# Filling of a fused state-space and expert kernel: group 0's steps earlier in the order, the input weights on a semaphore of their own, w1 split on ACT and POOL, and R of two image pairs on two row tiles

### What does this kernel compute?

```python
x = x + conv(ln(x), ...)                     # x: 32 images of 16 x 16 tokens, 64 channels, float32
#   xbcdt = u @ W_in                         # V (128), B (16), C (16), dt (8)
#   dA = softplus(dt + dt_bias) * -exp(A_log)
#   KV = einsum('bls,blhp->bhsp', B, V * dA) # one per image
#   y = einsum('bls,bhsp->blhp', C, KV) + V * D
#   out = (layernorm(y) * gamma + beta) @ W_out
t = tokens(x)
#   logits = ln(t) @ Wg + bg; the two largest, softmax over them -> w_dense
#   for e in range(8):
#       out += w_dense[:, e] * (gelu(ln(t) @ W1[e] + b1[e]) @ W2[e] + b2[e])
x = t + ffn(ln(t), ...)
```

### What does the change do?

In the filling, all engines take group 0's steps ahead of what other groups and the constants need. The four loads of the input projection's weights come first and have a semaphore of their own, and the split of these weights leaves `prepare_weights`. The load of x is cut in four, the last half of the tokens behind the experts' weights. The scaling and splitting of w1 moves from DVE to ACT (scaling and high part) and POOL (low part), in two halves. `rg_of` no longer runs pair by pair over all 128 rows: it takes 64 rows of `wc_t` and `kg` for each pair, alternately on the upper and the lower row tile, in one call with the waits of both.

```diff
+        X_LOADS = ((0, 1), (1, 2), (2, 4), (4, GROUPS))
...
         def _(sp):
-            for n, (g, end) in enumerate(((0, 1), (1, 2), (2, GROUPS))):
+            def load_x(n):
+                g, end = X_LOADS[n]
                 sp.dma_start(by_image(x1[:, g * TILES * C:end * TILES * C]),
                              x_v[:, g * IMAGES:end * IMAGES]).then_inc(x_in[n], 16)
+            load_x(0)
+            load_x(1)
             sp.dma_start(b1_r[:, :], b1.rearrange("e (c p) -> (e c) p", p=P)).then_inc(b1_loaded, 16)
+            sp.wait_ge(vbd_loaded, 16 * 4)
+            load_x(2)
             sp.wait_ge(conv_loaded, N_CONV)
...
                 rows = slice(half * C, (half + 1) * C)
+                sp.dma_start(w1_2[rows, :].rearrange("p (e h) -> p e h", e=EXPERTS),
+                             W1.rearrange("e d h -> d e h")).then_inc(w1_loaded, 16)
+            for half in range(2):
+                rows = slice(half * C, (half + 1) * C)
                 sp.dma_start(wg2[rows, :], Wg).then_inc(ffn_loaded, 16)
-                sp.dma_start(w1_2[rows, :].rearrange("p (e h) -> p e h", e=EXPERTS),
-                             W1.rearrange("e d h -> d e h")).then_inc(ffn_loaded, 16)
+            sp.dma_start(bg_b[:, :], bg.unsqueeze(0).to_broadcast([P, EXPERTS])).then_inc(ffn_loaded, 16)
             sp.dma_start(w2_s[:, :, :].rearrange("p (e c) d -> p e c d", c=HALVES),
                          W2.rearrange("e (c p) d -> p e c d", p=P)).then_inc(ffn_loaded, 16)
-            sp.dma_start(bg_b[:, :], bg.unsqueeze(0).to_broadcast([P, EXPERTS])).then_inc(ffn_loaded, 16)
             for k in range(2):
...
                              allow_slow_non_contiguous=True).then_inc(b2_loaded, 16)
+            load_x(3)
             def store_gates(g):
...
+            def low_w1(part):
+                cols = slice(part * EXPERTS * HIDDEN // 2, (part + 1) * EXPERTS * HIDDEN // 2)
+                pool.wait_ge(w1_high, part + 1)
+                ins = pool.tensor_tensor(w1_lo[:, cols], w1_2[:, cols], w1_hi[:, cols], ALU.subtract)
+                if part == 1:
+                    ins.then_inc(w_split_lo, 1)
             def fill():
                 scales_in(0)
+                low_half(0)
                 scales_in(1)
-                low_half(0)
                 low_half(1)
+                add_bw(0)
                 scales_in(2)
-                add_bw(0)
+                low_half(2)
+                low_w1(0)
+                scales_in(3)
+                finish_mix(0)
+                low_half(3)
+                scales(0)
+                low_w1(1)
                 add_bw(1)
-                low_half(2)
                 add_bw(2)
-                scales_in(3)
-                low_half(3)
-                finish_mix(0)
                 add_bw(3)
-                scales(0)
             def turn(g):
...
         def _(act):
+            for rows in (slice(0, C), slice(C, P)):
+                act.dma_start(w_vbd[rows, 0:D_INNER + D_STATE],
+                              W_in[:, 0:D_INNER + D_STATE]).then_inc(vbd_loaded, 16)
+                act.dma_start(w_vbd[rows, D_INNER + D_STATE:VBD],
+                              W_in[:, D_INNER + 2 * D_STATE:]).then_inc(vbd_loaded, 16)
             small = [
...
                 ins.then_inc(prep_act, 1)
-                act.activation(neg_a[:, :], a_log[:, :], ACT.Exp).then_inc(prep_act, 1)
+            def exp_a_log():
+                act.wait_ge(conv_loaded, N_CONV)
+                act.activation(neg_a[:, :], a_log[:, :], ACT.Exp).then_inc(exp_a, 1)
+            def scale_w1(part):
+                cols = slice(part * EXPERTS * HIDDEN // 2, (part + 1) * EXPERTS * HIDDEN // 2)
+                if part == 0:
+                    act.wait_ge(w1_loaded, 32)
+                act.activation(w1_2[:, cols], w1_2[:, cols], ACT.Copy, scale=WSCALE).then_inc(w1_scaled, 1)
+                act.wait_ge(w1_scaled, part + 1)
+                act.copy(w1_hi[:, cols], w1_2[:, cols]).then_inc(w1_high, 1)
             def copy_ut(g):
...
             def copy_kg(g):
...
                 if g > 0:
-                    act.wait_ge(S["rg_psum"], 2 * g)
+                    act.wait_ge(S["rg_psum"], g)
                 act.copy(kg[:, :], kg_p[:, 0:RG]).then_inc(S["kg_sbuf"], 1)
             def squares(g, b):
...
             def fill():
                 copy_ut(0)
+                for part in range(3):
+                    copy_vbd(0, part)
+                exp_a_log()
+                softplus(0)
+                copy_ut(1)
                 prepare_weights()
                 for part in range(3):
-                    copy_vbd(0, part)
-                copy_ut(1)
-                softplus(0)
+                    copy_vbd(1, part)
                 copy_rg_const()
                 copy_b1()
-                for part in range(3):
-                    copy_vbd(1, part)
-                copy_ut(2)
-                softplus(1)
                 copy_kvt(0)
                 copy_kg(0)
+                softplus(1)
+                scale_w1(0)
+                scale_w1(1)
+                copy_ut(2)
+                for b in range(IMAGES):
+                    squares(0, b)
                 for part in range(3):
                     copy_vbd(2, part)
+                copy_kvt(1)
+                copy_kg(1)
+                copy_ut(3)
                 softplus(2)
...
                 for b in range(IMAGES):
-                    squares(0, b)
-                copy_kvt(1)
-                copy_kg(1)
-                copy_ut(3)
+                    squares(1, b)
                 flip_out(0)
-                for b in range(IMAGES):
-                    squares(1, b)
                 tanh_of(0)
             def turn(g):
...
             def transposes(g):
                 pe.wait_ge(S["us_ready"], g + 1)
-                if g in (1, 2):
-                    pe.wait_ge(S["ut_sbuf"], g)
+                if g == 1:
+                    pe.wait_ge(S["ut_sbuf"], 1)
+                if g == 2:
+                    pe.wait_ge(S["rg_sum"], 1)
                 if g == 3:
...
-            def rg_of(g, pair):
-                if pair == 0:
-                    pe.wait_ge(S["kg_sbuf"], g + 1)
-                elif g < 2:
+            def rg_of(g):
+                pe.wait_ge(S["kg_sbuf"], g + 1)
+                if g == 0:
+                    pe.wait_ge(S["ut_sbuf"], 2)
+                elif g == 1:
                     pe.wait_ge(S["ut_sbuf"], 3)
...
                     pe.wait_ge(S["wdt_sbuf"], g - 1)
-                for b in range(2 * pair, 2 * pair + 2):
-                    ins = pe.matmul(rg_p[:, pair, b % 2 * RG:(b % 2 + 1) * RG], wc_t[:, b, :], kg[:, :],
-                                    start=(b % 2 == 0), stop=True, skip_group_check=True)
+                for j in range(2):
+                    for pair in range(2):
+                        rows = slice(pair * C, (pair + 1) * C)
+                        ins = pe.matmul(rg_p[:, pair, j * RG:(j + 1) * RG], wc_t[rows, 2 * pair + j, :], kg[rows, :],
+                                        start=(j == 0), stop=True, skip_group_check=True)
                 ins.then_inc(S["rg_psum"], 1)
             def y_of(g, b):
...
             def fill():
                 transposes(0)
-                prepare_weights()
                 for part in range(3):
                     vbd_of(0, part)
+                prepare_weights()
                 transposes(1)
-                prepare_rg_const()
                 for part in range(3):
                     vbd_of(1, part)
-                transposes(2)
+                prepare_rg_const()
                 kv_of(0)
                 kg_of(0)
-                rg_of(0, 0)
-                rg_of(0, 1)
+                rg_of(0)
+                transposes(2)
+                for b in range(IMAGES):
+                    y_of(0, b)
                 for part in range(3):
                     vbd_of(2, part)
-                for b in range(IMAGES):
-                    y_of(0, b)
                 kv_of(1)
                 kg_of(1)
-                rg_of(1, 0)
-                rg_of(1, 1)
+                rg_of(1)
                 transposes(3)
-                flip(0)
                 for b in range(IMAGES):
                     y_of(1, b)
+                flip(0)
                 pe.wait_ge(w_split, 1)
                 logits_of(0)
+                pe.wait_ge(w_split_lo, 1)
                 pe.wait_ge(prep_act, PREP_B1_S)
...
                     if p == 2 and has(b):
-                        rg_of(b, 0)
+                        rg_of(b)
                     if p >= 4 and has(b):
...
                             vbd_of(c, 2)
-                    if p == 2 and has(b):
-                        rg_of(b, 1)
                     if p == 3 and has(a):
...
             def stats_in(g):
-                if g < len(x_in):
-                    dve.wait_ge(x_in[g], 16)
+                for n, (at, end) in enumerate(X_LOADS):
```

(50 more changed lines are left out.)

### What does the profiler show before the change?

One profiled execution on the slowest core, in us unless ns is written; L12 is line 12 of the kernel. 1 busy time (PEld: TensorE's weight loads), 2 busy tenths in 40 slices (PEclk: granted clock), 3 DMA queues, 4 the chain that ended last, 5 costly groups with the idle time before them and its releaser, 6 DMA issues.

```text
span 334.1 us, 6281 instructions
## 1 busy us (share of the span) xinstructions
PE 287.8 (86%) x2116; PEld 123.9 (37%) x2116; DVE 234.9 (70%) x717; ACT 211.8 (63%) x420; POOL 160.9 (48%) x131
## 2 busy tenths in 40 slices
PE   0275450989999999999999999999999999989993
PEld 0264440643334333434344434443344333323331
DVE  4689767648885979698969896969594646732234
ACT  0162431878786968696868777976657667656650
POOL 4463163061487129841995099507730673243060
PEclk9995856779999999999999999999999999999999
DMA  7580000017127201720182016301540156117111
GB/s 209 117 132 2 0 1 0 3 33 184 40 60 168 33 17 37 188 49 0 58 183 52 1 47 171 73 2 37 151 102 0 37 122 133 32 39 182 37 33 31
DMA packets 47264, 23.37 MB, mean 70 GB/s; under 512 B 6896, under 2 KB 46464, under 8 KB 47232
## 3 DMA queue, kind: packets, MB, share of 16 engines
q1 hardware_dynamic: 46032, 22.84, 28.6%
q10 hardware_dynamic: 1200, 0.13, 0.3%
HBM read 20.59 MB, written 2.36 MB: 69 GB/s over the span
## 4 chain that ended last, share of the span: by engine, by line
PE 76%; DVE 7%; ACT 3%; issue 2%; POOL 1%; DVEq 0%
PE bank L768 34%; PE bank L754 25%; PE bank L712 4%; PE bank L725 4%; PE bank L672 2%; PE bank L741 1%; PE bank L699 1%; PE bank L691 1%; DVE hw L1118 1%; PE bank L781 1%; DVE wd L1121 1%; PE bank L804 1%; DVE out_s L1140 1%; ACT sq L515 1%; ACT h L547 1%
## 5 line engine op out<-in xcount | busy, mean ns | idle before, releaser
L547 ACT ACTIVATE h<-bank,b_c 128x1024 f32<-128x1024 f32 x128 | 135.8, 1112 | 44.4 <-PE bank L754 43.7
L768 PE MATMUL bank<-h,w_s 128*64 128x512 f32 x512 | 123.5, 604 | 0.0
L1131 DVE SCALAR_TENSOR_TENSOR wy<-bank,b_c,gb 128x512 f32<-128x512 f32 x64 | 47.5, 746 | 51.1 <-PE bank L768 50.8
L754 PE MATMUL bank<-xt,w_hi 64*128 64x512 f16 x512 | 77.9, 383 | 0.3 <-ACT h L547 0.2
L259 POOL TENSOR_TENSOR acc<-acc,wy 128x512 f32<-128x512 f32 x46 | 65.9, 1432 | 16.5 <-DVE wy L1131 14.1
L259 POOL TENSOR_TENSOR acc<-wy 128x512 f32<-128x512 f32 x8 | 10.1, 1266 | 92.7 <-PE bank L804 85.8
L768 PEld LDWEIGHTS bank<-h,w_s 128*64 128x64 f32 x512 | 31.2, 136 | 53.2 <-issue 51.5
L754 PE MATMUL bank<-xt,w_lo 64*128 64x512 f16 x256 | 49.1, 380 | 0.0
L754 PEld LDWEIGHTS bank<-xt,w_hi 64*128 64x128 f16 x512 | 19.8, 95 | 33.7 <-ACT h L547 12.3
L894 DVE BATCH_NORM_STATS2 st<-x 128x6 f32<-128x64 f32 x128 | 17.7, 211 | 18.7 <-POOL x L375 14.8
L368 POOL TENSOR_TENSOR rstd_y<-veps_y,neg_half 128x8 f32<-128x8 f32 x8 | 14.1, 1757 | 18.7 <-DVE veps_y L1075 18.3
(11 more groups left out here) (123 smaller groups left out, 453.3 us busy)
## 6 DMA issues: line engine op xcount, KB each, us to landing
gb<-gates_dram SPq DMA_DIRECT2D x128, 128.0 KB, 4.7
out_dram<-out_s SPq DMA_DIRECT2D x8, 256.0 KB, 2.3
w<-in_L_ffn_W_dram SPq DMA_DIRECT2D x2, 512.0 KB, 6.1
x<-in_x_dram SPq DMA_DIRECT2D x2, 256.0 KB, 3.3
w_s<-in_L_ffn_W_dram SPq DMA_DIRECT2D x1, 512.0 KB, 8.0
gates_dram<-wdt SPq DMA_DIRECT2D x8, 32.0 KB, 1.8
w_vbd<-in_L_conv_W_in_dram ACTq DMA_DIRECT2D x2, 36.0 KB, 3.3
w_vbd<-in_L_conv_W_in_dram ACTq DMA_DIRECT2D x2, 2.0 KB, 4.5
```

Source lines behind the costliest of these rows:

```text
L547: act.activation(h32[c % BUFS][:, :], z_p[c % 2][:, :], ACT.Gelu, bias=b1_c[:, c:c + 1], scale=1.0 / WSCALE).then_inc(S["h_ready"], 1)
L754: ins = pe.matmul(z_p[c % 2][:, k * HALF:(k + 1) * HALF], w[rows, c * P:(c + 1) * P], xt[g % 2][rows, part * HALF:(part + 1) * HALF], star ...
L768: ins = pe.matmul(y_p[e % 2][k * C:(k + 1) * C, :], w2_s[:, c, :], h32[c % BUFS][:, k * HALF:(k + 1) * HALF], start=(c == HALVES * e), sto ...
L1131: dve.scalar_tensor_tensor(out=wy[e % WBUFS][:, :], in0=y_p[e % 2], scalar=b2_c[:, e:e + 1], in1=gb[e][:, :], op0=ALU.add, op1=ALU.mult).t ...
```

### What were the times without the change?

| | before |
|---|---|
| median of three runs | 335.1 us |
| the profiled execution's own time | 335.99 us |
| its span | 334.1 us |
| PE busy | 287.8 us (86%) |
| DVE busy | 234.9 us (70%) |
| ACT busy | 211.8 us (63%) |
| POOL busy | 160.9 us (48%) |
| share of the chain that ended last | PE 76%, DVE 7%, ACT 3% |

### What was predicted before the run?

Until the first expert product a chain of short steps, no engine, was the bound; afterwards PE was busy nine tenths of nearly every slice. 335.1 - 12 (filling) - 1 (R) = 322 us, 8 times in 10 between 317 and 328.

### Faster or slower?

Change in run time: -3.2%.

The kernel takes 324.97 us, the median of four runs (324.67 to 325.41), against 335.49 us in four runs of the kernel before beside them. The ratio is 0.9684, with a 95% interval of 0.9655 to 0.9713: 10.5 us faster.

The account below looks back on a forecast made before the run.

Parts of the forecast that it names:

- the filling: Stretch before PE's first expert product: new orders put that product 12 us earlier.
- a chain of short steps handed between engines: Until the first expert product at 62.52 us: this chain, no single engine, sets the time.
- group 0's step inputs: On DVE before the first product: start at about 15.5 us instead of 19.70, after the weight preparation.
- its constant: Group 0's constant for R, added on DVE: at about 27 us instead of 34.08.
- the first expert product at 49 to 51 us: PE's first expert product, by following the new orders to the end: 12 us earlier than 62.52 us.
- POOL's w1 halves: POOL's two passes of w1's split, before the first product: mostly in POOL's idle time.
- moving its split off DVE: w1's split before the first product: leaves DVE, where its low half alone takes 2.29 us; part paid back.
- ACT's passes: Four passes for w1 on ACT, ahead of group 0's squares: about 4 us.
- The semaphore of the input weights: Start of the kernel: the first projection no longer waits for all eleven small loads; no separate size given.
- R on two row tiles: R's matmuls on PE: overlap saves 0.5 to 0.8 us per group, 1 us counted over six turns.
- the copies ahead of R: R waits for the last part of the next group's copies ahead of a second product, taking some of the saving.

### Why was the prediction right, and where it missed?

The forecast was 322 us, with 317 to 328 as its range, and faster; 324.97 us was measured. Direction and range were right; the filling was sized too favourably by some 4 us, and 1.6 us that nobody forecast came in turn 0.

**Main cause.** The gain comes from the order of the work in the filling: group 0's steps no longer stand behind other groups' steps and constants. With the three other parts undone (R over all rows, w1 on DVE, one wait for all small loads) and the order kept, the kernel took 327.1 us beside 335.98 of the kernel before: 8.9 us of about 10.5, with an interval from 6.6 to 10.8. The order of the loads, x in four loads instead of three, and R in one call instead of two stayed in that run; what they are worth was not separated. One piece of the order, DVE adding group 0's constant for R ahead of group 1's steps and group 3's statistics, is worth about 3 us (328.55 us without it, 3.6 more; 2.8 by the ratios to the kernel before). In the traces group 0's gates come 7.64 us earlier with the whole change (57.92 against 65.56), and 6.17 us earlier with the order kept and the three parts undone (59.39).

**What bounds the filling.** The prediction named a chain of short steps handed between engines. That is right for before, and right for the first 27 us after: group 0's step inputs were put at 15.5 us and came at 15.54, its constant at about 27 and came at 26.30. Later the bound changed: DVE, busy 20.9 of the 21.7 us from 30.0 to 51.7, sets the time until group 0's expert norm is over.

**The step that failed: the first expert product at 49 to 51 us.** It came at 54.50. The forecast put nothing for DVE's instructions growing longer beside POOL's, and called POOL's w1 halves mostly idle time. But the new order puts POOL's w1 half and three additions of bw beside group 0's expert norm, whose four instructions took 7.26 us instead of 2.49. With POOL's half of w1 and its additions of bw moved out of this stretch, the first product started at 50.90 us, inside the forecast. That this is no free gain was shown too: the moved work slowed group 1's norm in turn 0 instead, turn 0 took 29.08 us instead of 22.36, and the whole 327.88 us. Merely delaying POOL until the norm was over slowed the next four DVE instructions by 4.9 us, and 324.22 us was measured.

The same collision explains most of w1: moving its split off DVE was expected to help and to be partly paid back on ACT. ACT's passes took 4.1 us, as said, and they were still there in the run whose first product started at 50.90 us, so they are not what the filling missed. POOL's halves fell into idle time of POOL only. With the split back on DVE alone the kernel took 323.85 us, no slower: DVE's split took 4.2 us, but the low half of group 0's R took 0.96 instead of 2.67 us and the norm's four instructions 5.46 instead of 7.26. What was left of their slowing came from the additions of bw.

The Trainium skill, page "SBUF — State Buffer", section "SBUF: two separate sides", describes this: VectorE and GpSimd share one port pair, and whichever starts first holds it for its whole instruction; on VectorE's side that is an instruction in a 2-port mode, or one with two SBUF inputs against a GpSimd instruction that reads SBUF. The trace agrees for the w1 half: POOL's ran from 44.23 to 46.41 us, and the DVE instruction issued at 44.35 ended at 46.97, 0.56 us after it, where alone it takes 0.68. DVE's statistics, which read one input, took 1.10 to 1.12 us everywhere, the ones beside POOL's additions too. The trace does not show it for POOL's rstd instruction: DVE's product of V, with two SBUF inputs, ran wholly inside one and took 1.22 us, as it does alone.

```profile
32.16 1.64 POOL L354 TENSOR_TENSOR rstd<-veps,neg_half 128x8 f32<-128x8 f32 x1 [3.01 <-DVE veps L949]
32.46 1.22 DVE L1073 TENSOR_TENSOR v<-v,da 128x1024 f32<-128x1024 f32 x1
```

**The semaphore of the input weights.** The prediction counted it among the waits removed. That wait cost nothing here: with all loads waited for, the split starts at 11.24 instead of 9.20 us and is over at 11.84, still before the transposed tokens arrive (12.7 us), and the kernel took 324.76 us.

**R on two row tiles.** Forecast: 0.5 to 0.8 us of PE per group, some of it lost to a wait, 1 us in all. A group's eight instructions took 0.81 us, against 1.70 in the two calls of before and 1.57 with all rows in one call, so the tiles saved 0.76; undoing it lengthened the span by 0.9 us and the median by 1.1. The size was about right and the wait was another: not the copies ahead of R, but the flip of the next group's tokens, which waited up to 0.89 us for DVE's sum of R in turns 0 to 4 and so gave nearly all of it back there. DVE, late with the same steps as before, set the start of the flip. Only between group 5's and group 6's gates, where no flip waited for that sum, were 0.86 us kept (32.38 instead of 33.24). The Trainium skill, page "TensorEngine Tiling (Array Packing)", section "Key Properties", says that different tiles can load weights and multiply in parallel; 0.81 against 1.57 us agrees, for float32 weights of 64 rows.

**What was not foreseen.** Turn 0 is 1.63 us shorter. Before, TensorE's granted clock was 0.50 (1.2 GHz, the lower of its two levels) from 70.5 to 72.5 us, in turn 0, after PE had been busy 2.5 of the 4 us ahead; the first products of step 2 took from 70.46 to 73.13 us, 2.7 in all. After the change it was 1.00 from 60.5 us to the end of turn 0, and the same instructions took 1.3 us, from 62.87 to 64.17. With R over all rows turn 0 was as short (22.20 us), so it is not R. Why the clock fell in one and not in the other was not tested. No step of the forecast has this gain, so it was luck that it hid part of the missed 4 us.

### What carries over to other kernels?

When work is moved to an idle engine, look at what runs beside it: GpSimd's idle time is only free where VectorE is not in instructions that read two inputs from SBUF, convert or apply a constant, and the price is paid on whichever engine is on the chain. In a filling, first find the one chain that ends in the first product and let nothing of other groups stand ahead of it on any engine; that paid 8.9 us here by the medians, while the three finer measures together paid one or two. A saving on a full PE counts only if the next thing it does is not waiting for an engine that the saving left untouched: check the start of the next waiting instruction, not the length of the one made shorter.

### What did the runs show of the hardware?

A VectorE instruction that reads two inputs from SBUF or converts, issued beside a run of GpSimd's 128x512 additions, loses about 0.95 us in most places, whatever its size: 0.69 became 1.64, 0.43 became 1.37, 0.23 became 1.19, 0.22 became 1.28. So does one that applies a constant (0.19 became 1.16). When a long GpSimd instruction has just started it loses nearly all of that one's length (0.29 became 2.18, beside a subtraction of 128x1024 that took 2.12). Many small VectorE steps are thus hit harder than a few large ones. VectorE's sum into the output, which reads PSUM and SBUF, lost nothing: it took 0.68 us seven times with GpSimd's addition beside it. Nor did GpSimd's rstd of 128x8 cost VectorE anything (1.22 us inside it, 1.22 alone). GpSimd loses too: three additions of bw took 3.75 us beside some of these steps and 4.78 beside others.

In this kernel the lost time was nearly the same wherever POOL's block (half of w1's low part and three additions of bw) was put next to DVE's chain: 4.8 us on the norm of group 0 and 4.9 us on the four steps behind it. With two of the additions it was 3.8 us on three steps in turn 0.
